# A two-layer transformer with masked attention: masks moved off TensorE, and loops written out

## What was changed

The loops in `pipeline` and in the attention are written out. The scores that are exponentiated get 16 spare rows in their operands: the key operand has a one in the row of its own block of 64 tokens, the query operand -1e30 in the rows of later blocks, so whole masked blocks of 64 come out of the same matmul; what is left of the diagonal blocks is set to zero on GpSimd after the exponential, and the products with V wait for that. The scores for the maxima are no longer masked on TensorE: for the pieces with a diagonal block VectorE adds a mask to the scores, head by head, in the instruction that takes the maximum.

```diff
@@ -25,7 +25,9 @@
 NPART = 3
 NPROD = 6
 NROW = NPROD * HD
-KROWS = NROW + 2 * NPART
+EDGE = 64
+NEDGE = T // EDGE
+KROWS = NROW + 2 * NPART + NEDGE
 MASKED = -1.0e30
 EPS = 1e-5
 SA, CA, GA, SB, CB, GB = range(6)
@@ -85,14 +87,7 @@
 def pipeline(eng, step, total, unroll, first, lag):
 
 
-    loops = (total - first) // unroll
-    for k in range(first):
-        step(At(0, unroll, k), True, k)
-    if loops > 0:
-        with eng.Fori(0, loops) as base:
-            for k in range(first, first + unroll):
-                step(At(base, unroll, k), True, first)
-    for s in range(first + loops * unroll, total + lag):
+    for s in range(total + lag):
         step(At(s // unroll, unroll, s % unroll), s < total, s)
 
 
@@ -119,8 +114,8 @@
             sem(n) for n in ("c_in", "wmod_in", "silu_c", "mod_mm", "mod_raw", "mod_sgn", "mod_abs", "mod_done", "mod_st"))
         id_set, id_done, tr_done, ev_done = sem("id_set"), sem("id_done"), sem("col_tr"), sem("col_ev")
         alp = K["alp"]
-        al, alr, one = sb("al", [P, P]), sb("alr", [P, 2, P]), sb("one", [P, 1])
-        al_in, al_step, one_set, ones = sem("al_in"), sem("al_step"), sem("one_set"), sem("ones")
+        al, alr, edge = sb("al", [P, P]), sb("alr", [P, 2, P]), sb("edge", [P, 2, T], BF16)
+        al_in, al_step, edge_set, ones = sem("al_in"), sem("al_step"), sem("edge_set"), sem("ones")
         block = local.enter_context(nc.Block())
 
         @block.sync
@@ -143,27 +138,34 @@
             pool.memset(K["ident"][:, :], 0.0).then_inc(id_set, 1)
             pool.memset(K["ident_bf"][:, :], 0.0).then_inc(id_set, 1)
             pool.memset(K["mask_qk"][:, :], 0.0).then_inc(id_set, 1)
-            pool.memset(K["mask_kq"][:, :], 0.0).then_inc(id_set, 1)
-            pool.wait_ge(id_set, 4)
+            pool.wait_ge(id_set, 3)
             for t in ("ident", "ident_bf"):
                 pool.affine_select(out=K[t][:, :], in_=K[t][:, :], compare_op=ALU.not_equal, fill=1.0,
                                    base=0, pattern=[[-1, P]], channel_multiplier=1).then_inc(id_done, 1)
 
-            pool.affine_select(out=K["mask_qk"][:, :], in_=K["mask_qk"][:, :], compare_op=ALU.is_ge, fill=MASKED,
+            pool.affine_select(out=K["mask_qk"][:, 0:P], in_=K["mask_qk"][:, 0:P], compare_op=ALU.is_ge, fill=MASKED,
                                base=0, pattern=[[1, P]], channel_multiplier=-1).then_inc(id_done, 1)
-
-            pool.affine_select(out=K["mask_kq"][:, :], in_=K["mask_kq"][:, :], compare_op=ALU.is_ge, fill=MASKED,
-                               base=0, pattern=[[-1, P]], channel_multiplier=1).then_inc(id_done, 1)
-            pool.wait_ge(id_done, 4)
+            q_edge, k_edge, own = edge[:, 0, :], edge[:, 1, :], (NROW + 2 * NPART) * EDGE
+            pool.wait_ge(edge_set, 2)
+
+            pool.affine_select(out=q_edge, in_=q_edge, compare_op=ALU.is_ge, fill=0.0,
+                               base=own - EDGE, pattern=[[1, T]], channel_multiplier=-EDGE).then_inc(edge_set, 1)
+
+            pool.affine_select(out=k_edge, in_=k_edge, compare_op=ALU.is_ge, fill=0.0,
+                               base=own, pattern=[[1, T]], channel_multiplier=-EDGE).then_inc(edge_set, 1)
+            pool.wait_ge(edge_set, 4)
+            pool.affine_select(out=k_edge, in_=k_edge, compare_op=ALU.is_ge, fill=0.0,
+                               base=EDGE - 1 - own, pattern=[[-1, T]], channel_multiplier=EDGE).then_inc(edge_set, 1)
+            pool.wait_ge(id_done, 3)
 
         @block.scalar
         def _(act):
             act.wait_ge(c_in, 16 * 2 * KD)
             act.activation(sct[:, :, :, :], ct[:, :, :, :], ACT.Silu).then_inc(silu_done, 1)
-            act.wait_ge(one_set, 1)
-            for rows in (K["QS"], K["KS"]):
-                rows = rows[NROW:KROWS, :, :, :].rearrange("p g h t -> p (g h t)")
-                act.activation(rows, one[NROW:KROWS, :].to_broadcast(rows.shape), ACT.Copy).then_inc(ones, 1)
+            act.wait_ge(edge_set, 6)
+            for i, rows in enumerate((K["QS"], K["KS"])):
+                rows = rows[NROW:KROWS, :, :, :].rearrange("p g h t -> p (g h) t")
+                act.activation(rows, edge[NROW:KROWS, i, :].unsqueeze(1).to_broadcast(rows.shape), ACT.Copy).then_inc(ones, 1)
 
         @block.tensor
         def _(pe):
@@ -189,7 +191,10 @@
 
         @block.vector
         def _(dve):
-            dve.memset(one[:, :], 1.0).then_inc(one_set, 1)
+            dve.memset(edge[:, 0, :], MASKED).then_inc(edge_set, 1)
+            dve.memset(edge[:, 1, :], 1.0).then_inc(edge_set, 1)
+            dve.wait_ge(edge_set, 5)
+            dve.memset(edge[NROW:NROW + 2 * NPART, :, :], 1.0).then_inc(edge_set, 1)
             dve.wait_ge(al_in, 16)
             dve.tensor_copy(alp[:, 0, :], al[:, :]).then_inc(al_step, 1)
             dve.wait_ge(al_step, 1)
@@ -517,7 +522,7 @@
         s_mm, s_max, g_tr, g_ev, g_step, g_joined, gc_set, g_parts = (
             sem(n) for n in ("s_mm", "s_max", "g_tr", "g_ev", "g_step", "g_joined", "gc_set", "g_parts"))
         g_put = [sem(f"g_put{g}") for g in range(NG)]
-        t_mm, p_done, pv_done, passed = sem("t_mm"), sem("p_done"), sem("pv_done"), sem("passed")
+        t_mm, p_done, p_masked, pv_done, passed = sem("t_mm"), sem("p_done"), sem("p_masked"), sem("pv_done"), sem("passed")
         oT_out, o_tr, r_done, o_done, o_st = sem("oT_out"), sem("o_tr"), sem("r_done"), sem("o_done"), [sem("o_st0"), sem("o_st1")]
         block = local.enter_context(nc.Block())
 
@@ -527,11 +532,7 @@
                 return At(n // NG, NG, n % NG) if n < total else None
             step(at(0), None)
             step(at(1), None)
-            step(at(2), at(0))
-            with eng.Fori(0, B - 1) as base:
-                for k in range(1, NG + 1):
-                    step(At(base, NG, k + 2), At(base, NG, k))
-            for u in range((B - 1) * NG + 1, total):
+            for u in range(total):
                 step(at(u + 2), at(u))
 
         def is_first(u):
@@ -548,6 +549,14 @@
             return None if u is None or is_first(u) else u.back(1)
 
         LAST = At(B - 1, NG, NG - 1)
+
+        def is_diagonal(piece):
+
+            i, c, heads, w = piece
+            return c * CH + w == (QT - i) * P
+
+        DIAGONALS = [j for j in range(NE_) if is_diagonal(EXPS[j])]
+        ND = len(DIAGONALS)
 
         def weights(i, h, c, w):
 
@@ -607,10 +616,22 @@
                 wait(pool, g_step, m.times(3, 3))
                 pool.tensor_tensor(gp[:, sl, 2, :], gr[:, sl, :], gp[:, sl, 1, :], ALU.subtract).then_inc(g_parts, 1)
 
+            def drop_masked(u, j):
+
+                i, c, heads, w = EXPS[j]
+                t = Ps[:, i - SMALL, :, :] if i >= SMALL else Pr[:, i % 2, :, :]
+                own = t[:, heads[0]:heads[-1] + 1, c * CH + w - P:c * CH + w]
+                wait_before(pool, p_done, u.times(NE_, j + 1), passed)
+                pool.affine_select(out=own, in_=own, compare_op=ALU.is_ge, fill=0.0,
+                                   base=0, pattern=[[0, len(heads)], [-1, P]], channel_multiplier=1).then_inc(p_masked, 1)
+
             def step(m, u):
                 joined = joined_before(m, u)
-                if joined is not None:
-                    split(joined)
+                for j in range(NE_):
+                    if j == G_AT and joined is not None:
+                        split(joined)
+                    if u is not None and j in DIAGONALS:
+                        drop_masked(u, j)
             units(pool, step)
 
         @block.tensor
@@ -629,10 +650,7 @@
                     wait(pe, g_ev, u.times(1, after))
                 for n, h in enumerate(heads):
                     p = pT[:, place % RING, n * w:(n + 1) * w]
-                    diagonal = c * CH + w == (kt + 1) * P
-                    last = pe.matmul(p, KS[0:KROWS, g, h, kt * P:(kt + 1) * P], QS[0:KROWS, g, h, c * CH:c * CH + w], start=True, stop=not diagonal)
-                    if diagonal:
-                        last = pe.matmul(p[:, w - P:w], K["ident_bf"][:, :], K["mask_kq"][:, :], start=False, stop=True)
+                    last = pe.matmul(p, KS[0:KROWS, g, h, kt * P:(kt + 1) * P], QS[0:KROWS, g, h, c * CH:c * CH + w], start=True, stop=True)
                 last.then_inc(t_mm, 1)
 
             def scores_for_max(m, j):
@@ -753,9 +769,15 @@
                 for j, (qt, c, heads, w) in enumerate(MAXES):
                     if m is not None:
                         wait(dve, s_mm, m.times(NM, j + 1))
-                        dve.tensor_reduce(Gc[:, m.k % 2, c, :].rearrange("p (h t) -> p h t", t=QT)[:, heads[0]:heads[-1] + 1, qt],
-                                          pS[:, j % RING, 0:len(heads) * w].rearrange("p (h w) -> p h w", w=w),
-                                          AX.X, ALU.max, negate=True).then_inc(s_max, 1)
+                        maxima = Gc[:, m.k % 2, c, :].rearrange("p (h t) -> p h t", t=QT)
+                        if c == 0:
```

(15 more changed lines are left out.)

## What the kernel has to compute

```python
scale = 1.0 / math.sqrt(hd)
attn = jnp.einsum('bhqd,bhkd->bhqk', q, k) * scale
# bias[h, q, k] = -slope[h] * |k - q|, and -inf where k < q
attn = attn + _build_alibi_bias(H, T)
attn = jax.nn.softmax(attn, axis=-1)
out = jnp.einsum('bhqk,bhkd->bhqd', attn, v)
```

## Where the time went without the edit

| | |
|---|---|
| time, median of 3 | 4322.66 us (4315.96 to 4324.23) |
| profiled execution: time, span | 4326.34 us, 4324.6 us |
| TensorE, VectorE busy | 3502.0 us (81%), 3545.3 us (82%) |
| ScalarE, GpSimd busy | 2272.3 us (53%), 2379.0 us (55%) |
| instructions | 73104 |
| mean granted clock of TensorE | 0.878 |
| instruction queues | 201 packets, 3.29 MB, and 200 packets, 1.64 MB |

### One profiled run, no edit

How to read it: one execution, slowest core, us unless ns; L and a number is a source line. 1 busy time by engine, 2 the same in 40 slices (tenths; PEclk the granted TensorE clock), 3 DMA queues, 4 the chain that set the end, 5 groups by cost and what they waited for, 6 DMA issues and landing times. The chain is left out here.

```text
span 4324.6 us, 73104 instructions
## 1 busy us (share of the span) xinstructions
PE 3502.0 (81%) x23500; PEld 1669.9 (39%) x23500; DVE 3545.3 (82%) x5194; ACT 2272.3 (53%) x3974; POOL 2379.0 (55%) x1810
## 2 busy tenths in 40 slices
PE   5979999999996699999676777777777777777567
PEld 3634444444443455555322222222222222222156
DVE  4767777777773799999649999998999999999966
ACT  5626666666665233333246566666566565665421
POOL 1100000000000588888448988888888899888823
PEclk8979999999998799999887788888788877888589
DMA  4884445544442111111112222222222222221222
GB/s 146 284 154 65 71 70 76 80 66 71 66 70 53 45 46 46 45 43 39 33 42 61 61 62 50 52 66 68 56 67 64 55 66 63 60 51 43 55 91 81
DMA packets 274031, 300.61 MB, mean 70 GB/s; under 512 B 34559, under 2 KB 204662, under 8 KB 273622
## 3 DMA queue, kind: packets, MB, share of 16 engines
q1 hardware_dynamic: 273630, 295.68, 30.9%
HBM read 210.22 MB, written 84.51 MB: 68 GB/s over the span
## 5 line engine op out<-in xcount | busy, mean ns | idle before, releaser
L1657 POOL TENSOR_TENSOR d_dBu<-d_dtu,d_Bn 128x1024 f32<-128x1024 f32 x512 | 1202.9, 2376 | 157.9 <-DVE d_h L1724 157.8
L756 DVE TENSOR_REDUCE b_Gc<-b_pS 128x1 f32<-128x512 f32 (+4 forms) x1248 | 748.3, 645 | 272.4 <-PE b_pS L647 164.5
L1503 ACT ACTIVATE d_dA<-d_dt,d_decay 128x512 f32<-128x512 f32 x1024 | 688.8, 687 | 432.4 <-DVE d_h L1724 416.5
L729 ACT ACTIVATE b_P<-b_pT 128x512 f32<-128x512 f32 (+1 forms) x1120 | 583.4, 574 | 398.4 <-PE b_pT L635 233.4
L1724 DVE TENSOR_TENSOR_SCAN d_h<-d_dA,d_dBu 128x512 f32<-128x512 f32 x512 | 587.2, 1203 | 60.1 <-ACT d_dA L1503 51.6
L1724 DVE TENSOR_TENSOR_SCAN d_h<-d_dA,d_last_h,d_dBu 128x512 f32<-128x512 f32 x512 | 616.0, 1262 | 18.0 <-ACT d_dA L1503 14.7
L602 POOL CAST b_gp<-b_gT 32x128 bf16<-32x128 f32 x32 | 9.0, 281 | 1054.4 <-ACT b_gT L713 1054.4
L645 PE MATMUL b_pS<-KS,QS 99*128 99x512 bf16 (+3 forms) x1536 | 474.5, 338 | 46.0 <-DVE b_Gc L756 23.7
L633 PE MATMUL b_pT<-QS,KS 102*128 102x512 bf16 (+3 forms) x1536 | 470.6, 330 | 37.5 <-issue 21.1
L1731 DVE TENSOR_TENSOR d_h<-d_h,d_C 128x2048 f32<-128x2048 f32 x192 | 433.7, 2259 | 0.7 <-PE d_C L1386 0.7
L1386 PE MATMUL d_C<-d_bc,d_pick 96*128 96x512 bf16 x256 | 119.5, 467 | 361.3 <-DVE d_h L1731 349.4
(11 more groups left out here) (297 smaller groups left out, 6074.0 us busy)
## 6 DMA issues: line engine op xcount, KB each, us to landing
d_Bn<-scratch_bs SPq DMA_DIRECT2D x64, 1024.0 KB, 8.3
scratch_parts<-a_part SPq DMA_DIRECT2D x48, 512.0 KB, 4.0
QS<-scratch_parts SPq DMA_DIRECT2D x192, 128.0 KB, 6.9
KS<-scratch_parts SPq DMA_DIRECT2D x192, 128.0 KB, 7.1
scratch_v<-a_v SPq DMA_DIRECT2D x16, 1024.0 KB, 7.4
V<-scratch_v SPq DMA_DIRECT2D x32, 512.0 KB, 11.3
a_x<-in_L_attn_x_dram SPq DMA_DIRECT2D x16, 512.0 KB, 7.1
scratch_o<-b_O SPq DMA_DIRECT2D x16, 512.0 KB, 10.3
```

Source lines behind the costliest of these rows:

```text
L729: act.activation(t[:, heads[0]:heads[-1] + 1, c * CH:c * CH + w], pT[:, place % RING, 0:len(heads) * w].rearrange("p (h w) -> p h w", w=w) ...
L756: dve.tensor_reduce(Gc[:, m.k % 2, c, :].rearrange("p (h t) -> p h t", t=QT)[:, heads[0]:heads[-1] + 1, qt], pS[:, j % RING, 0:len(heads) ...
L1503: act.activation(dA[:, m % 2, :], dt[:, c.k % 2, m, :], ACT.Exp, scale=decay[:, m, n:n + 1]).then_inc(dA_d, 1)
L1657: pool.tensor_tensor(dBu[:, n % 2, 2 * j:2 * j + 2, :], dtu[:, c.k % 2, 2 * j:2 * j + 2, :], Bn[:, n // BG % 2, n % BG, :].unsqueeze(1).to ...
```

## On the chip

The edit saved 2.5% of the run time.

The kernel after takes 4211.93 us (4207.32 to 4214.34) against 4322.53 us before: the ratio is 0.9745, 95% interval 0.9731 to 0.976. The forecast was 4190 us in a range of 4110 to 4270. The profiled execution after took 4207.32 us, with a span of 4205.4 us.

The account below looks back on a forecast made before the run. The prediction took TensorE to bound the attention and summed 4322.66 - 74 (masks) - 31 (attention loop) - 21 (state space loop) - 8 (other loops) = 4189 us. It predicted 4190 us, range 4110 to 4270.

Parts of the forecast that it names:

- TensorE sets the pace of the attention: Attention: TensorE is the limiting engine, busy 96.33 of 100 us without a loop's turn, against VectorE's 75.31.
- The masks: Attention: removing 64 mask matmuls per unit frees 3.5 us of TensorE; 2.3 us comes through, times 32: 74 us.
- the lost part: Attention: three banks between engines and products with V waiting for GpSimd lose part; about 30.7 us per unit.
- VectorE's added work: Attention: masked maxima and small pieces taken by single heads raise VectorE's need from 24.8 to about 25.5 us per unit.
- its latency among the losses: Attention: products with V also wait for GpSimd's masking, 22 short instructions per unit; no separate size given.
- The loops: 60 us forecast: All looping stages: writing loops out saves 31 us in attention, 21 in the state space stage, 8 in the other two.
- seven turns of 4.5 us, 31 us: Attention: writing the loop out removes seven turns at 4.5 us each, saving 31 us.
- the forecast's unit without turns: Attention: a unit averages 34.1 us; with 4.5 us per turn of four units, one without it lasts 33.0 us.
- three turns at some 7 us are 21 us: State space stage: VectorE's 11.8 us wait was read as a turn; removing three turns saves 21 us.
- the 8 us forecast for both: Feed-forward stage and projection: writing out their two loops saves some 8 us together.
- Instructions executed hardly change in number: Whole kernel: the instruction count stays about the same, so nothing is added for fetching instructions.
- The way to slower: Attention: masked maxima cost 1.2 us instead of 0.69, VectorE about 41 us per unit, total 4520 us; slower 0.09.

## Afterwards

### Why the prediction was right in direction and range, and 22 us too optimistic in its time

The kernel became 111 us faster, from 4322.53 to 4211.93 us. Writing the loops out gave 46 us of it: with that alone the kernel took 4276.34 us. Taking the mask matmuls off TensorE gave the other 64 us, because TensorE sets the pace of the attention and its busy time per unit of work fell from 31.5 to 28.3 us.

**What bounds.** The forecast said that TensorE sets the pace of the attention. With the loops alone written out TensorE is busy 96% of 600 us of it, VectorE 75%: that held before. After the change it holds only in part: TensorE 93%, VectorE 86%.

**The masks: right mechanism, 74 us forecast, 64 measured.** The change removes 64 mask matmuls per unit of one sequence and four heads, which the forecast priced at 3.5 us of TensorE. It let 2.3 us of it through, from 33.0 to 30.7 us. The kernel that has only its loops written out takes 32.72 us per unit and the changed one 30.37: 2.35 us. The forecast counted its gain 32 times. The last three of the 31 gaps between units, with no maxima left to take, gained only 2.8 us together, so the attention gained 69 us in the traces; between the medians, 4276.34 and 4211.93 us, it is 64. That 2.3 us came so near was luck in part: the lost part was set without a working, and of the two reasons given for it, VectorE and GpSimd, only the first held.

**Where the other 1.15 us of the 3.5 went.** TensorE's busy time per unit fell from 31.50 to 28.26 us, by 3.24 and not by 3.5, and its idle time rose from 1.2 to 2.1 us. VectorE's masking is the largest single cause of the loss, and it was shown by relieving VectorE. With the mask of the maxima left out on every engine, and TensorE's instructions unchanged, the kernel took 4186.48 us, 25 us less than the changed kernel, and 29.72 us per unit in place of 30.37. VectorE's masking therefore takes 0.65 us per unit, of which at most 0.17 may be due to another instruction that was made shorter with it, a bound in place of an inversion. The term that was too small is VectorE's added work: 0.7 us per unit forecast, from 24.8 to 25.5, and 1.5 measured, from 24.48 to 25.99. A masked maximum of 512 columns starts every 0.65 us where a plain one starts every 0.60, 20 times per unit, which is 1.0 us; the rest is in the smaller pieces, that are now taken head by head. The Trainium skill, "VectorE: DVE Perf Modes", section "Two Vector instructions with no wait between them", says that an operation that also writes out its accumulator is two instructions, the main one and a read of the accumulator. The trace agrees: 32 reads per unit, 142 ns each, mostly under the next instruction. The remaining 0.5 us is lost even without the masking. Some 0.2 us of it is the busy time that did not fall as forecast; for the rest, TensorE still idles 1.5 us per unit there, against 1.2 with the loops alone written out: in 600 us it waits 17.3 us for VectorE and 10.7 us for ScalarE's copy of the turned maxima, each once per unit. The ring of three banks was left as it is in every run, so that a deeper ring would give time back is not shown.

**The halves are worth different amounts.** With the maxima's mask put back on TensorE the kernel took 4230.82 us, with the other put back 4248.39 us, against 4211.93 with neither. Of the 56 us of TensorE at which each half was priced, 36 come through for the scores that are exponentiated, whose mask costs no instruction on TensorE or VectorE, and 19 for the maxima, whose mask VectorE has to pay for.

**GpSimd: the forecast counted its latency among the losses, and there is next to none.** Without its masking the kernel took 4208.31 us, the unit stayed at 30.37 us, and every other engine's busy time is the same to 0.1 us in 600. Only the last two gaps between units became shorter, by 2.0 us together. Its 22 selects per unit, 290 ns for 128 columns, finish behind pieces that TensorE has to do anyhow.

**The loops: 60 us forecast, 46 measured, and the step that failed.** Written out alone they bring the kernel to 4276.34 us. A turn is the jump from the end of a loop's body back to its start. In the attention seven turns of 4.5 us, 31 us, were forecast, and 33 measured. That is luck: seven passes have six jumps back, and each cost 5.4 us, so that a count one too high made up for a price too low. The low price is also why the forecast's unit without turns was 33.0 us and not 32.72. At a turn TensorE, ScalarE and VectorE stood: TensorE was idle for 3.69 us with nothing to wait for, and its granted clock had a mean of 0.83 of the full 2.4 GHz over the ten microseconds from 740 us on. The branch on TensorE's queue lasts 3.5 to 4.2 us each of the six times that it jumps, and 76 ns the seventh time, when it falls through. The Trainium skill, "Runtime: NRT & Kernel Launch", section "Instruction fetch mechanics", says that a taken branch to a place outside the instruction window forces a fetch before execution can go on; the trace agrees in that the idle time lies at the taken branch, has no releaser and is gone without it, and in that not every jump costs so much (in the projection's loop TensorE's branch lasts 0.24 us at most), but it doesn't show the fetch itself. The failed step is "In the state space stage VectorE once waits 11.8 us for an exponential, where I see a turn; three turns at some 7 us are 21 us". That wait is the stage's first scan waiting for its first input, and it is still there, 12.26 us, with the loops out. The real gain there is 11.0 us. The loop there makes three passes and so has two turns, and the trace before had them elsewhere. VectorE waits 6.16 us at 2939 us, in the steady part of the stage, and 5.24 us at 3416 us, each time while the branch on TensorE's queue lasts 8.3 and 7.3 us:

```profile
2939.27 4.57 DVE L1724 TENSOR_TENSOR_SCAN d_h<-d_dA,d_dBu 128x512 f32<-128x512 f32 x4 [6.16 <-ACT d_dA L1503]
```

So the forecast counted three turns where there are two, and priced one at 7 us where the stage gained 5.5 us for each. The feed-forward stage gained 6.6 us and the projection about 1, which is the 8 us forecast for both. By stages in the traces the loops are 51 us, five more than between the medians, since the profiled executions lie at different ends of their runs.

**Instructions.** "Instructions executed hardly change in number" was wrong in fact and without effect on the sum: writing the loops out took away 10,178 of 73,104: 10,832 register and branch instructions fewer, since straight code waits on constants, and 654 semaphore instructions more.

**The risk.** The way to slower, a masked maximum of 1.2 us because it writes its sums back to PSUM, did not come: it takes 710 ns.

### What to carry to other kernels

When work leaves the busiest engine, price what it adds to the second busiest from starts in the timeline, not only from durations, and expect part of the gain to be given back when the two needs come near each other: here, with 28.3 and 26.0 us per unit, 0.65 of 3.5 us. Moving it to an engine with room, or into rows of an operand that are there anyhow, kept more here. Find a loop's turn by the branch in the view of the loop's own line, and by an idle stretch that several engines share, that has no releaser and that comes back with the loop's period, and count the jumps back, which are one fewer than the passes. The single long wait at the start of a stage was here its start. To size two changes made together, make one alone: here a third of what the attention gained, 33 of 101 us, belongs to the loops.

### What the runs showed of the hardware that was not expected

An instruction of VectorE that adds a mask and takes the maximum over 512 columns of PSUM, writing its sums back, takes 710 ns against 688 for the plain reduction, and successive ones start 0.65 us apart against 0.60. Its result comes through a second instruction of 142 ns. A key operand of 118 rows in place of 102 costs nothing: a matmul of 512 columns has a mean of 383 ns after against 385 to 386 before. A jump back in the attention's loop costs 5.4 us: TensorE's branch lasts 3.5 to 4.2 us, and on VectorE and ScalarE, at the turn at 740 us, the next instruction starts 2.9 and 3.2 us after the branch, while on GpSimd's queue it starts 0.2 us after. In the state space stage TensorE's branch lasts 8.3 and 7.3 us, in the projection and the feed-forward stage 0.24 us at most.
